# Decoder layer with 16 experts: the shared expert reads its turned input from the gate's copy

## The chip, the cores and the metric

The kernel runs on one core of a Trainium2 chip. The metric is the time of one execution on the device in microseconds, as the median of several runs.

## The reference

The layer is attention with a softmax over features, cross-attention over 1601 keys, and a mixture of 16 experts with a shared expert, each with a residual sum and a layer norm. The part at issue, for T = 2048 tokens of 256 features in float32:

```python
probs = jax.nn.softmax(xf @ gate_w.T, axis=-1)
top_w, top_idx = jax.lax.top_k(probs, 4)
top_w = top_w / jnp.sum(top_w, axis=-1, keepdims=True)
...
act = jax.nn.silu(h1) * h3            # 16 experts, hidden size 128
moe_out = jnp.einsum('ted,te->td', eout, combine)
shared = jax.nn.silu(xf @ sw1.T) * (xf @ sw3.T) @ sw2.T
return (moe_out + shared).reshape(bsz, seq_len, dim)
```

## The kernel before

The cross-attention runs in four chunks of 512 tokens. Behind each chunk the normed rows (x2) are turned into `x2T` for the gate's logits; rows of the first three chunks are scattered to `sorted_d` by expert while the next chunks are attended, and those of the last chunk in the expert stage. The expert stage is one list WORK of 95 tiles of 128 rows: 16 shared tiles and 79 expert tiles, in the order 6 shared, 6 expert, then 8 times a shared and an expert one, then experts with the last two shared tiles among them. Each tile passes through two turns of its rows (`turn_rows`), a copy to `xT_in` (`copy_rows`), two products (`inner`), the activation, its turn (`turn_act`) and a last product (`outer`); TensorE turns the rows of tile i + 3 just before the first products of tile i + 1. SyncE issues the loads of the expert tiles in the order of WORK, the first 14 places ahead of its loop. Both kinds of tile have their rows turned on TensorE.

Of the kernel before, what the change touches and what calls it, by code (L numbers as in the profile page):

```python
# [5 lines left out]
F32 = mybir.dt.float32  # L6
# [4 lines left out]
ALU = mybir.AluOpType  # L11
# [4 lines left out]
P = 128  # L16
# [86 lines left out]
WORK = mixed("s" * 6 + "e" * 6 + "se" * 8 + "e" * 42 + "s" + "e" * 11 + "s" + "e" * 12, _shared, _expert)  # L103
X_SLOTS = 18
X_SIGNALS = 12
CLEARED = 12
Y_SLOTS = 12
Y_SIGNALS = 6
# [30 lines left out]
def decoder_layer(nc, a, out):  # L139
    with ExitStack() as ctx:  # L140
# [7 lines left out]
        kparts_d = nc.dram_tensor("kparts_d", (LEVELS, DIM, KEYS), F32).ap()  # L148
        qparts_d = nc.dram_tensor("qparts_d", (LEVELS, DIM, SEQ), F32).ap()
        sorted_d = nc.dram_tensor("sorted_d", (SLOT_TILES * P, ROW), F32).ap()  # L150
        given_d = nc.dram_tensor("given_d", (SEQ * TOPK + X_SLOTS * P, DIM), F32).ap()
        order_d = [nc.dram_tensor(f"order_d{n}", (P, 2), I32).ap() for n in range(2)]
        ones_d = nc.dram_tensor("ones_d", (P, P), F32).ap()
# [112 lines left out]
        def r3(at, n):  # L266
# [18 lines left out]
        w_shared = sb("w_shared", [P, W_PARTS, DIM])  # L285
        x_in = sb("x_in", [P, X_SLOTS, ROW])
        xT_in = sb("xT_in", [P, 3, DIM])
        tanh_h = sb("tanh_h", [P, 2, HID])
        silu_h = sb("silu_h", [P, 2, HID])
        act_h = sb("act_h", [P, 2, HID])  # L290
# [7 lines left out]
            sb(name, [P, EXPERTS]) for name in ("last_of", "part_of_last", "match", "missing", "kept"))  # L298
        order_work = sb("order_work", [P, 16])
        needed, base = (sb(name, [P, TPC + 1, EXPERTS]) for name in ("needed", "base"))  # L300
        opened_now, late_ends, step_up, step_from, late_to, ups = (
            sb(name, [P, TPC, EXPERTS]) for name in ("opened_now", "late_ends", "step_up", "step_from", "late_to", "ups"))
        less_missing = sb("less_missing", [P, EXPERTS])
        tiles_of, ends, start, count, reach = (
            sb(name, [P, EXPERTS]) for name in ("tiles_of", "ends", "start", "count", "reach"))
# [3 lines left out]
        def sems(*names):  # L309
# [42 lines left out]
            "out_written")  # L352
        num_turned, rows_divided, attn_turned, half_attn_ready = sems(
            "num_turned", "rows_divided", "attn_turned", "half_attn_ready")
        vec_step = sem("vec_step")
        pool_step = sem("pool_step")

# [76 lines left out]
        IN_TURN = []  # L434
        for i in range(-AHEAD, len(WORK) + BEHIND):
            IN_TURN.extend(LAST.get(i, ()))
            if i + AHEAD < len(WORK):
                IN_TURN.append(("tile", i + AHEAD))

        def turn_bank(what, k):  # L440
# [3 lines left out]

        def shared_until(i):
            return sum(kind == "shared" for kind, _ in WORK[:i])

        def experts_until(i):
            return sum(kind == "expert" for kind, _ in WORK[:i])
# [52 lines left out]
        def _(sp):  # L502
# [152 lines left out]
            def name_tiles(v):  # L655
# [7 lines left out]
                for k in range(n):  # L663
                    tile_at[v + k] = got[k]

            def all_sorted(stage):
                for half in range(2):
                    sp.wait_ge(scattered[stage][half], 16 * TOPK * STAGE_HALF[stage])

            def load_tile(i):  # L670
                kind, v = WORK[i]
                if kind == "expert":
                    if v % EXPERT_LOAD == 0 and v:
                        name_tiles(v)
                    if v == 0:
                        for stage in range(STAGES - 1):
                            all_sorted(stage)
                    if v == FULL_FIRST:
                        all_sorted(STAGES - 1)
                    if v >= X_SLOTS:  # L680
                        sp.wait_ge(y_stored[v % Y_SIGNALS], 16 * ((v - X_SLOTS) // Y_SIGNALS + 1))
                    if v >= X_SIGNALS:
                        sp.wait_ge(ld_in[v % X_SIGNALS], 16 * (v // X_SIGNALS))
                    sp.dma_start(x_in[:, v % X_SLOTS, :],
                                 sorted_d.rearrange("(t p) n -> t p n", p=P)[bass.ds(tile_at[v], 1), :, :]
                                 .rearrange("o p n -> (o p) n")).then_inc(ld_in[v % X_SIGNALS], 16)

# [18 lines left out]
            for s in range(STEPS):  # L706
                G, kt = divmod(s, KT)
                if kt == 0 and 1 <= G and G + 3 < CHUNKS * GROUPS:
                    stack_queries(G + 3)
                if kt == MOVE_NUM_AT and G >= 1:  # L710
                    move_num(G - 1)
                if kt == MOVE_DEN_AT and G >= 1:
                    move_den(G - 1)
                    spread_den(G - 1)
                if kt == STACK_MAX_AT and G + 1 < CHUNKS * GROUPS:
                    stack_max(G + 1)
                if kt in (2, 9) and 0 <= 2 * (G - 1) + kt // 9 < len(CLEARS):
                    if G == 1 and kt == 2:
                        sp.wait_ge(cleared_rows, 2)
                    clear_sorted(2 * (G - 1) + kt // 9)  # L720
                if s == KT + 6:
                    load_shared()
                if s == STEPS - 3:
                    load_order(0)
                if s == STEPS - 1:
                    name_tiles(0)
                if s in LOADS_AT:
                    e = LOADS_AT[s]
                    if e < BELOW:
                        sp.wait_ge(ring_full, emptied(KT * G - 1, GROUP - 1))  # L730
                    else:
                        sp.wait_ge(pv_done, KT * (CHUNKS * GROUPS - 2))
                    load_expert(e)
# [245 lines left out]
        def _(act):  # L979
# [96 lines left out]
            def copy_x2T(c, k, n):  # L1076
                act.wait_ge(ring_full, n + 1)
                if c >= 1:
                    act.wait_ge(ring_full, extra_slot("logits", (c - 1, 1)) + 1)
                act.activation(x2T[:, k, :], ring(n), ACT.Copy).then_inc(ring_read, 1)  # L1080

            def copy_logits(c, half, n):
# [21 lines left out]

            def last_x2T(k):
                act.wait_ge(x2T_ready, k + 1)
                act.activation(x2T[:, k, :], turn_bank("x2T", k), ACT.Copy).then_inc(x2T_copied, 1)  # L1107

            def last_logits():
# [8 lines left out]
                               turn_bank("rank", 0)[:, 0:2 * TPC * EXPERTS], ACT.Copy).then_inc(rank_copied, 1)  # L1118

            def copy_rows(i):  # L1120
                act.wait_ge(xT_ready, i + 1)
                if i >= 3:
                    act.wait_ge(h_ready, i - 2)
                act.activation(xT_in[:, i % 3, :], turn_bank("tile", i)[:, 0:DIM], ACT.Copy).then_inc(xT_copied, 1)  # L1124
# [59 lines left out]
            for i in range(-AHEAD, len(WORK) + BEHIND):  # L1184
                if i == 0:
                    copy_attended()
                for what, k in LAST.get(i, ()):
                    if what == "x2T":
                        last_x2T(k)
                    elif what == "logits":  # L1190
                        last_logits()
                    elif what == "rank":
                        last_rank()
                if i == 8:
                    exp_gate(CHUNKS - 1)
                if i + 3 < len(WORK):
                    copy_rows(i + 3)
                if 0 <= i + 1 < WHOLE_SILU:
                    tanh(i + 1)
                elif WHOLE_SILU <= i + 1 < len(WORK):  # L1200
                    silu(i + 1)
                if 0 <= i - 1 < len(WORK):
                    copy_act(i - 1)
                if 0 <= i - 2 < len(WORK):
                    take_out(i - 2)
# [3 lines left out]
        def _(pe):  # L1209
# [338 lines left out]
            def turn_free(what, k):  # L1548
# [4 lines left out]
                    return  # L1553
                had, m = IN_TURN[n]
                if had == "tile":
                    pe.wait_ge(xT_copied, m + 1)
                elif had == "proj":
                    pe.wait_ge(co_read, GATE_FIRST + m + 1)
                elif had == "x2T":
# [6 lines left out]
            def turn_rows(i):  # L1566
                kind, v = WORK[i]
                turn_free("tile", i)
                if kind == "expert":
                    pe.wait_ge(ld_in[v % X_SIGNALS], 16 * (v // X_SIGNALS + 1))  # L1570
                    rows = x_in[:, v % X_SLOTS, :]
                else:
                    pe.wait_ge(x2_ready, v + 1)
                    rows = x_sb[:, v, :]
                for k in range(DK):
                    mm = pe.transpose(turn_bank("tile", i)[:, k * P:(k + 1) * P], rows[:, k * P:(k + 1) * P], ident[:, :])  # L1576
                mm.then_inc(xT_ready, 1)
# [20 lines left out]
            def inner(i):  # L1598
# [10 lines left out]
                            pe.wait_ge(ld_we[part], 16 * 3 * 4)  # L1609
                if i >= 2:  # L1610
                    pe.wait_ge(act_ready, i - 1)
                pe.wait_ge(xT_copied, i + 1)
                for k in range(DK):
                    mm = pe.matmul(bank(6 + i % 2)[:, 0:2 * HID], xT_in[:, i % 3, k * P:(k + 1) * P],  # L1614
                                   part_of(kind, v, k), start=(k == 0), stop=(k == DK - 1))
                mm.then_inc(h_ready, 1)

# [62 lines left out]
            for i in range(-AHEAD, len(WORK) + BEHIND):  # L1680
                if i == 0:
                    turn_attended()
                for what, k in LAST.get(i, ()):
# [6 lines left out]
                        last_logits()  # L1690
                    elif what == "rank":
                        last_ranks()
                if i + 3 < len(WORK):
                    turn_rows(i + 3)
                if i == -2:
                    turn_num()
# [11 lines left out]
        def _(dve):  # L1708
# [342 lines left out]
            def slots_last():  # L2051
# [9 lines left out]
                link(dve.tensor_tensor(  # L2061
                    by_step, by_step,
                    step_up[:, :, :].rearrange("p k (o e) -> p k o e", o=1).broadcast_to([P, n, n, EXPERTS]), ALU.mult))
                link(dve.tensor_reduce(ups[:, :, :], past.rearrange("p (k t) e -> p t e k", k=n), X, ALU.add))
                link(dve.scalar_tensor_tensor(out=late_to[:, :, :], in0=ups[:, :, :], scalar=float(P), in1=late_to[:, :, :],
                                              op0=ALU.mult, op1=ALU.add))
                link(dve.tensor_tensor(
                    hot, hot, late_to[:, :, :].rearrange("p t (o e) -> p t o e", o=1).broadcast_to([P, n, TOPK, EXPERTS]),
# [277 lines left out]
```

## Time and profile before

| what | value |
|---|---|
| time, median of 3 runs | 946.94 us (946.93 to 949.27) |
| profiled execution, its own time | 944.81 us |
| profiled execution, span | 943.0 us |
| TensorE (PE) busy | 894.4 us, 95% of the span |
| VectorE (DVE) busy | 712.2 us, 76% |
| ScalarE (ACT) busy | 665.7 us, 71% |
| GpSimd (POOL) busy | 302.4 us, 32% |
| chain that ended last, share of PE | 74% |

The span is what the profiler saw from the first to the last instruction. The chain that ended last is followed back from the end: at each step to what released it, or to the instruction ahead of it on its engine. The expert stage begins at about 755 us of the span.

### The profile page before, as it was taken

To read this page: it belongs to the slowest core of one execution; us is meant where nothing else is said; L and a number is where in the kernel's file an instruction comes from. 1 tells how busy PE (TensorE), PEld (TensorE's weight loads), DVE (VectorE), ACT (ScalarE), POOL (GpSimd) and SP (SyncE) were. 2 spreads that over 40 slices of the span, in tenths; PEclk is the share of its full clock that TensorE was granted. 3 is DMA by queue.
4 is the path that set the end of the run, shared out by engine and by line. 5 is a ranking of instruction groups with operands and counts; after the bars stand their busy time and mean duration, and the time that the engine had idled before them with its cause. 6 is when DMAs were issued, how large, how long until landed. Compare 5 with 4: busy or idle time off the path is not lost.

```text
span 943.0 us, 19243 instructions
## 1 busy us (share of the span) xinstructions
PE 894.4 (95%) x6843; PEld 513.2 (54%) x6843; DVE 712.2 (76%) x1142; ACT 665.7 (71%) x1487; POOL 302.4 (32%) x352
## 2 busy tenths in 40 slices
PE   9998999889999999999999999998999999999992
PEld 5776876434444444444444444444444277888871
DVE  5334779789999998898998898998988355411686
ACT  4433675238888888888888788887778946677762
POOL 1609896520000001020001020003442635775664
PEclk9999999869999999999999999999999999999997
DMA  9205946610534321011010011011343543455795
GB/s 326 81 1 120 137 127 123 128 54 11 158 107 145 96 65 30 8 25 31 8 30 25 9 25 30 8 27 47 111 125 114 164 125 110 144 153 175 261 306 178
DMA packets 69843, 93.09 MB, mean 99 GB/s; under 512 B 15255, under 2 KB 52633, under 8 KB 69687
## 3 DMA queue, kind: packets, MB, share of 16 engines
q1 hardware_dynamic: 62068, 70.06, 27.5%
q0 software_dynamic: 6928, 18.82, 5.5%
q10 hardware_dynamic: 752, 2.98, 1.8%
q8 instruction: 56, 0.92, 0.4%
q14 instruction: 39, 0.31, 0.1%
HBM read 50.34 MB, written 39.40 MB: 95 GB/s over the span
## 4 chain that ended last, share of the span: by engine, by line
PE 74%; DVE 12%; ACT 4%; issue 3%; DMA 3%; POOL 3%; SPq 0%; POOLq 0%; DVEq 0%; ACTq 0%
PE psum L1431 20%; PE psum L1339 16%; PE psum L1417 9%; DVE mpart L1788 8%; PE psum L1614 7%; PE psum L1632 3%; PE psum L1263 2%; PE psum L1358 2%; PE psum L1228 2%; PE psum L1391 2%; PE psum L1576 2%; ACT region L1169 2%; PE psum L1289 2%; PE psum L1453 1%; POOL x_rows L804 1%
## 5 line engine op out<-in xcount | busy, mean ns | idle before, releaser
L1169 ACT ACTIVATE region<-psum 128x512 f32<-128x512 f32 (+1 forms) x832 | 448.6, 609 | 99.2 <-PE psum L1417 85.0
L1788 DVE TENSOR_REDUCE mpart<-psum 128x2 f32<-128x1024 f32 x384 | 462.0, 1222 | 35.4 <-PE psum L1339 31.3
L1431 PE MATMUL psum<-region 128*32 128x256 f32 (+1 forms) x3120 | 250.1, 393 | 1.9
L1339 PE MATMUL psum<-kstack,qstack 63*128 63x512 f32 (+1 forms) x1024 | 216.0, 450 | 13.6 <-DVE mpart L1788 12.4
L1339 PEld LDWEIGHTS psum<-kstack,qstack 63*128 63x128 f32 x1024 | 90.1, 188 | 184.7 <-issue 129.2
L1417 PE MATMUL psum<-qstack,kstack 64*128 64x512 f32 (+1 forms) x832 | 175.6, 410 | 0.4 <-DMA qstack<-max_d 0.4
L1431 PEld LDWEIGHTS psum<-region 128*32 128x32 f32 (+1 forms) x3120 | 62.1, 108 | 111.3 <-issue 79.3
L1417 PEld LDWEIGHTS psum<-qstack,kstack 64*128 64x128 f32 (+1 forms) x832 | 111.7, 183 | 15.8 <-ACT region L1169 13.0
L920 POOL TENSOR_TENSOR attnT<-num_c,den_c 128x512 f32<-128x512 f32 x7 | 9.1, 1304 | 327.2 <-DMA den_c<-den_d 327.2
L862 POOL DMA_INDIRECT given_d<-y_out,x_in x79 | 77.8, 985 | 49.0 <-ACT y_out L1149 40.1
L1614 PE MATMUL psum<-w_all,xT_in 128*128 x316 | 82.6, 384 | 2.8 <-DVE act_h L2155 2.4
L2155 DVE SCALAR_TENSOR_TENSOR act_h<-silu_h,psum 128x128 f32<-128x128 f32 x95 | 27.1, 286 | 69.0 <-ACT silu_h L1129 68.1
L1614 PEld LDWEIGHTS psum<-w_all,xT_in 128*128 128x128 f32 x316 | 53.9, 190 | 8.9 <-issue 4.3
L825 POOL DMA_INDIRECT sorted_d<-x_rows,slots x48 | 47.4, 988 | 35.4 <-PE psum L1417 25.5
L1129 ACT ACTIVATE silu_h<-psum 128x128 f32<-128x128 f32 x85 | 23.6, 278 | 34.2 <-PE psum L1614 34.2
L1632 PE MATMUL psum<-w_all,actT 128*128 x158 | 47.5, 383 | 0.0
L1149 ACT ACTIVATE y_out<-psum,x_in 128x256 f32<-128x256 f32 x79 | 37.5, 474 | 7.8 <-PE psum L1632 0.3
L1124 ACT ACTIVATE xT_in<-psum 128x256 f32<-128x256 f32 x95 | 35.8, 379 | 8.2 <-PE psum L1576 8.1
L1041 ACT ACTIVATE region<-psum,small 128x64 f32<-128x64 f32 x128 | 28.0, 332 | 15.2 <-DVE small L1799 15.1
L1784 DVE TENSOR_REDUCE mpart<-psum 128x8 f32<-128x528 f32 x32 | 22.6, 708 | 12.0 <-PE psum L1339 10.5
L1358 PE MATMUL psum<-region 128*128 128x256 f32 x128 | 30.9, 384 | 0.0
L1576 PE MATMUL psum<-ident,x_in 128*128 128x128 f32 x158 | 30.3, 273 | 0.3 <-ACT x2T L1107 0.2
(285 smaller groups left out, 1002.4 us busy)
## 6 DMA issues: line engine op xcount, KB each, us to landing
x_in<-sorted_d SPq DMA_DIRECT2D x79, 129.0 KB, 2.6
sorted_d<-x_in SPq DMA_DIRECT2D x6, 1548.0 KB, 8.1
given<-given_d SPq DMA_DIRECT2D x16, 512.0 KB, 5.3
qstack<-qparts_d SPq DMA_DIRECT2D x96, 64.0 KB, 2.3
qparts_d<-region SPq DMA_DIRECT2D x8, 512.0 KB, 3.0
kparts_d<-region SPq DMA_DIRECT2D x4, 800.5 KB, 12.0
kstack<-kparts_d SPq DMA_DIRECT2D x6, 400.2 KB, 10.0
kstack<-kparts_d ACTq DMA_DIRECT2D x6, 400.2 KB, 14.2
```

The costliest lines, as they stand in the source:

```text
L825: pool.indirect_dma_start(out=sorted_d[:, :], out_offset=bass.IndirectOffsetOnAxis(ap=slots[:, t, j:j + 1], axis=0), in_=row, in_offset=No ...
L862: pool.indirect_dma_start(out=given_d[:, :], out_offset=bass.IndirectOffsetOnAxis(ap=x_in[:, v % X_SLOTS, DIM:DIM + 1].bitcast(I32), axis= ...
L1149: act.activation(y_out[:, v % Y_SLOTS, :], bank(2 + i % 2)[:, 0:DIM], ACT.Copy, scale=x_in[:, v % X_SLOTS, DIM + 1:DIM + 2]).then_inc(y_co ...
L1169: act.activation(prob[0:rows_of, s % 3, j, :], ring(n)[0:rows_of], ACT.Exp).then_inc(ring_read, 1)
L1339: mm = pe.matmul(bank(unit_bank(u) + side)[:, at * w:(at + 1) * w], qstack[rows_of, buffer(G), p, t * P:(t + 1) * P], kstack[rows_of, g * ...
L1358: mm = pe.matmul(bank(3)[:, 0:DIM], qsT[:, t % 2, f * P:(f + 1) * P], fold[:, f, :], start=(f == 0), stop=(f == SF - 1))
L1417: pe.matmul(ring(n)[0:r], kstack[rows, g * PAIRS + p, kt * P:kt * P + r], qstack[rows, buffer(G), p, :], start=True, stop=True).then_inc(r ...
L1431: mm = pe.matmul(bank(NUM_BANK)[VW * j:VW * (j + 1), q], vals[0:r, g, kt, j, :], prob[0:r, s % 3, j, q], start=(kt == 0 and half == 0), st ...
L1576: mm = pe.transpose(turn_bank("tile", i)[:, k * P:(k + 1) * P], rows[:, k * P:(k + 1) * P], ident[:, :])
L1614: mm = pe.matmul(bank(6 + i % 2)[:, 0:2 * HID], xT_in[:, i % 3, k * P:(k + 1) * P], part_of(kind, v, k), start=(k == 0), stop=(k == DK - 1))
L1632: pe.matmul(bank(2 + i % 2)[:, 0:DIM], actT[:, i % 2, :], part_of(kind, v, DK), start=True, stop=True).then_inc(y_done, 1)
L1788: dve.tensor_reduce(mpart[:, G % 2, qt, :, p, n], both, X, ALU.max).then_inc(max_read, 1)
```

## The change

The chunks of `x2T` of the first three chunks are stored to a DRAM tensor `x2T_d`. Shared tiles 0 to 11 are loaded from it, already turned, into a ring of two places, `xT_shared`; shared tiles 12 to 15 read `x2T` in place. Shared tiles have no row turns on TensorE and no copy on ScalarE any more. (The diff also puts one small VectorE result into an existing buffer in place of `ups`.)

```diff
@@ -148,6 +149,7 @@
         kparts_d = nc.dram_tensor("kparts_d", (LEVELS, DIM, KEYS), F32).ap()
         qparts_d = nc.dram_tensor("qparts_d", (LEVELS, DIM, SEQ), F32).ap()
         sorted_d = nc.dram_tensor("sorted_d", (SLOT_TILES * P, ROW), F32).ap()
+        x2T_d = nc.dram_tensor("x2T_d", (DIM, GATE_FIRST * P), F32).ap()
         given_d = nc.dram_tensor("given_d", (SEQ * TOPK + X_SLOTS * P, DIM), F32).ap()
         order_d = [nc.dram_tensor(f"order_d{n}", (P, 2), I32).ap() for n in range(2)]
         ones_d = nc.dram_tensor("ones_d", (P, P), F32).ap()
@@ -285,6 +287,7 @@
         w_shared = sb("w_shared", [P, W_PARTS, DIM])
         x_in = sb("x_in", [P, X_SLOTS, ROW])
         xT_in = sb("xT_in", [P, 3, DIM])
+        xT_shared = sb("xT_shared", [P, SHARED_SLOTS, DK, P])
         tanh_h = sb("tanh_h", [P, 2, HID])
         silu_h = sb("silu_h", [P, 2, HID])
         act_h = sb("act_h", [P, 2, HID])
@@ -434,7 +438,7 @@
         IN_TURN = []
         for i in range(-AHEAD, len(WORK) + BEHIND):
             IN_TURN.extend(LAST.get(i, ()))
-            if i + AHEAD < len(WORK):
+            if i + AHEAD < len(WORK) and WORK[i + AHEAD][0] == "expert":
                 IN_TURN.append(("tile", i + AHEAD))
 
         def turn_bank(what, k):
@@ -444,6 +448,13 @@
 
         def shared_until(i):
             return sum(kind == "shared" for kind, _ in WORK[:i])
+
+        SHARED_AT = {v: i for i, (kind, v) in enumerate(WORK) if kind == "shared"}
+
+        def x2T_moves(v):
+
+
+            return 16 * (CHUNKS - 1 + max(v + 1, SHARED_SLOTS))
 
         def experts_until(i):
             return sum(kind == "expert" for kind, _ in WORK[:i])
@@ -663,12 +674,30 @@
                 for k in range(n):
                     tile_at[v + k] = got[k]
 
+            def store_x2T(c):
+                sp.wait_ge(ring_read, extra_slot("x2T", (c, 1)) + 1)
+                sp.dma_start(x2T_d.rearrange("(k p) n -> p k n", p=P)[:, :, c * CHUNK:(c + 1) * CHUNK],
+                             x2T[:, :, :]).then_inc(x2T_moved, 16)
+
+            def load_x2T(v):
+
+
+                if v == 0:
+                    sp.wait_ge(x2T_moved, 16 * (CHUNKS - 1))
+                if v >= SHARED_SLOTS:
+                    sp.wait_ge(x2T_moved, x2T_moves(v - 1))
+                    sp.wait_ge(h_ready, SHARED_AT[v - SHARED_SLOTS] + 1)
+                sp.dma_start(xT_shared[:, v % SHARED_SLOTS, :, :],
+                             x2T_d.rearrange("(k p) n -> p k n", p=P)[:, :, v * P:(v + 1) * P]).then_inc(x2T_moved, 16)
+
             def all_sorted(stage):
                 for half in range(2):
                     sp.wait_ge(scattered[stage][half], 16 * TOPK * STAGE_HALF[stage])
 
             def load_tile(i):
                 kind, v = WORK[i]
+                if kind == "shared" and SHARED_SLOTS <= v < GATE_FIRST:
+                    load_x2T(v)
                 if kind == "expert":
                     if v % EXPERT_LOAD == 0 and v:
                         name_tiles(v)
@@ -720,6 +749,12 @@
                     clear_sorted(2 * (G - 1) + kt // 9)
                 if s == KT + 6:
                     load_shared()
+                for c in range(CHUNKS - 1):
+                    if s == CHUNK_STEPS * (c + 1) + (34 if c < CHUNKS - 2 else 23):
+                        store_x2T(c)
+                if s == STEPS - KT - 4:
+                    for v in range(SHARED_SLOTS):
+                        load_x2T(v)
                 if s == STEPS - 3:
                     load_order(0)
                 if s == STEPS - 1:
@@ -1077,6 +1112,7 @@
                 act.wait_ge(ring_full, n + 1)
                 if c >= 1:
                     act.wait_ge(ring_full, extra_slot("logits", (c - 1, 1)) + 1)
+                    act.wait_ge(x2T_moved, 16 * c)
                 act.activation(x2T[:, k, :], ring(n), ACT.Copy).then_inc(ring_read, 1)
 
             def copy_logits(c, half, n):
@@ -1104,6 +1140,7 @@
 
             def last_x2T(k):
                 act.wait_ge(x2T_ready, k + 1)
+                act.wait_ge(x2T_moved, 16 * (CHUNKS - 1))
                 act.activation(x2T[:, k, :], turn_bank("x2T", k), ACT.Copy).then_inc(x2T_copied, 1)
 
             def last_logits():
@@ -1118,7 +1155,7 @@
                                turn_bank("rank", 0)[:, 0:2 * TPC * EXPERTS], ACT.Copy).then_inc(rank_copied, 1)
 
             def copy_rows(i):
-                act.wait_ge(xT_ready, i + 1)
+                act.wait_ge(xT_ready, experts_until(i + 1))
                 if i >= 3:
                     act.wait_ge(h_ready, i - 2)
                 act.activation(xT_in[:, i % 3, :], turn_bank("tile", i)[:, 0:DIM], ACT.Copy).then_inc(xT_copied, 1)
@@ -1193,7 +1230,7 @@
                         last_rank()
                 if i == 8:
                     exp_gate(CHUNKS - 1)
-                if i + 3 < len(WORK):
+                if i + 3 < len(WORK) and WORK[i + 3][0] == "expert":
                     copy_rows(i + 3)
                 if 0 <= i + 1 < WHOLE_SILU:
                     tanh(i + 1)
@@ -1553,7 +1590,7 @@
                     return
                 had, m = IN_TURN[n]
                 if had == "tile":
-                    pe.wait_ge(xT_copied, m + 1)
+                    pe.wait_ge(xT_copied, experts_until(m + 1))
                 elif had == "proj":
                     pe.wait_ge(co_read, GATE_FIRST + m + 1)
                 elif had == "x2T":
@@ -1566,12 +1603,8 @@
             def turn_rows(i):
                 kind, v = WORK[i]
                 turn_free("tile", i)
-                if kind == "expert":
-                    pe.wait_ge(ld_in[v % X_SIGNALS], 16 * (v // X_SIGNALS + 1))
-                    rows = x_in[:, v % X_SLOTS, :]
-                else:
-                    pe.wait_ge(x2_ready, v + 1)
-                    rows = x_sb[:, v, :]
+                pe.wait_ge(ld_in[v % X_SIGNALS], 16 * (v // X_SIGNALS + 1))
+                rows = x_in[:, v % X_SLOTS, :]
                 for k in range(DK):
                     mm = pe.transpose(turn_bank("tile", i)[:, k * P:(k + 1) * P], rows[:, k * P:(k + 1) * P], ident[:, :])
                 mm.then_inc(xT_ready, 1)
@@ -1609,9 +1642,20 @@
                             pe.wait_ge(ld_we[part], 16 * 3 * 4)
                 if i >= 2:
                     pe.wait_ge(act_ready, i - 1)
-                pe.wait_ge(xT_copied, i + 1)
+                if kind == "expert":
+                    pe.wait_ge(xT_copied, experts_until(i + 1))
+                elif v < GATE_FIRST:
+                    pe.wait_ge(x2T_moved, x2T_moves(v))
+                else:
+                    pe.wait_ge(x2T_copied, DK)
                 for k in range(DK):
-                    mm = pe.matmul(bank(6 + i % 2)[:, 0:2 * HID], xT_in[:, i % 3, k * P:(k + 1) * P],
+                    if kind == "expert":
+                        columns = xT_in[:, i % 3, k * P:(k + 1) * P]
+                    elif v < GATE_FIRST:
+                        columns = xT_shared[:, v % SHARED_SLOTS, k, :]
+                    else:
+                        columns = x2T[:, k, (v - GATE_FIRST) * P:(v - GATE_FIRST + 1) * P]
+                    mm = pe.matmul(bank(6 + i % 2)[:, 0:2 * HID], columns,
                                    part_of(kind, v, k), start=(k == 0), stop=(k == DK - 1))
                 mm.then_inc(h_ready, 1)
 
@@ -1690,7 +1734,7 @@
                         last_logits()
                     elif what == "rank":
                         last_ranks()
-                if i + 3 < len(WORK):
+                if i + 3 < len(WORK) and WORK[i + 3][0] == "expert":
                     turn_rows(i + 3)
                 if i == -2:
                     turn_num()
```

## Rows read from the trace of the kernel before

**Rows 1.** Timeline, TensorE, 763 to 767 us: start, length, line, out<-in, count.

```profile
763.04 1.03 PE L1614 MATMUL psum<-w_shared,xT_in 128*128 128x256 f32 x4
...
764.23 1.03 PE L1614 MATMUL psum<-w_shared,xT_in 128*128 128x256 f32 x4
...
765.64 0.38 PE L1576 MATMUL psum<-ident,x_in 128*128 128x128 f32 x2
765.86 1.03 PE L1614 MATMUL psum<-w_shared,xT_in 128*128 128x256 f32 x4
766.73 0.27 PE L1622 MATMUL psum<-ident,act_h 128*128 128x128 f32 x1
...
767.27 0.38 PE L1576 MATMUL psum<-ident,x_in 128*128 128x128 f32 x2
```

**Rows 2.** DMA issues, 735 to 800 us: count, KB each, median us to landing.

```profile
x_in<-sorted_d SPq DMA_DIRECT2D x25, 129.0 KB, 2.1
```

**Rows 3.** Busy time by stretch: length, PE, PEld, DVE, ACT, POOL, clock, DMA, GB/s.

```profile
800.00:830.00 30.00, 30.00 (x168) 25.29 (x166) 10.59 (x43) 20.15 (x70) 21.55 (x23) 1.00 0.44 138
```

More of the change, by code:

```diff
@@ L105 @@
 X_SIGNALS = 12
+SHARED_SLOTS = 2
 CLEARED = 12
@@ L300, in decoder_layer @@
         needed, base = (sb(name, [P, TPC + 1, EXPERTS]) for name in ("needed", "base"))
-        opened_now, late_ends, step_up, step_from, late_to, ups = (
-            sb(name, [P, TPC, EXPERTS]) for name in ("opened_now", "late_ends", "step_up", "step_from", "late_to", "ups"))
+        opened_now, late_ends, step_up, step_from, late_to = (
+            sb(name, [P, TPC, EXPERTS]) for name in ("opened_now", "late_ends", "step_up", "step_from", "late_to"))
         less_missing = sb("less_missing", [P, EXPERTS])
@@ L354, in decoder_layer @@
             "num_turned", "rows_divided", "attn_turned", "half_attn_ready")
+        x2T_moved = sem("x2T_moved")
         vec_step = sem("vec_step")
@@ L2063, in slots_last @@
                     step_up[:, :, :].rearrange("p k (o e) -> p k o e", o=1).broadcast_to([P, n, n, EXPERTS]), ALU.mult))
-                link(dve.tensor_reduce(ups[:, :, :], past.rearrange("p (k t) e -> p t e k", k=n), X, ALU.add))
-                link(dve.scalar_tensor_tensor(out=late_to[:, :, :], in0=ups[:, :, :], scalar=float(P), in1=late_to[:, :, :],
+                link(dve.tensor_reduce(opened_now[:, :, :], past.rearrange("p (k t) e -> p t e k", k=n), X, ALU.add))
+                link(dve.scalar_tensor_tensor(out=late_to[:, :, :], in0=opened_now[:, :, :], scalar=float(P), in1=late_to[:, :, :],
                                               op0=ALU.mult, op1=ALU.add))
```

## The prediction

> In the expert stage TensorE sets the time: between 800 and 830 us it is busy for 30.00 of 30 us [rows 3]. A tile takes 1.63 us there (765.64 to 767.27), of which the two row turns take 0.22, from 765.64 to the first product at 765.86 [rows 1]. The change takes these turns away for 16 shared tiles, so it can return at most 16 x 0.22 = 3.5 us. The 16 copies on ScalarE go too, off the path.
>
> Against it stands a new chain on SyncE's queue. Shared tiles 2 to 5 are loaded each after the one before has landed and after the first product of the tile two before it. A landing takes about 2.1 us [rows 2], with semaphore and issue about 2.5. I estimate load 2 at 757.7 and load 3 at 760.2; the third item's product, which ends near 763.5 as now, releases load 4, which lands at 766.0 and releases load 5. The first expert load stands behind load 5 in program order. It goes out at about 766.3, where it went at 761.0, and lands at 768.8. TensorE wants those rows at 765.64 [rows 1]: it stalls to 768.8, 3.2 us later than before. The six tiles before it have their saving inside this figure; the ten shared tiles behind it return 2.2 us. Net: +1.0 us.
>
> In the mixed stretch an expert load again stands behind a shared load that waits for a product. TensorE wants the rows 0.54 + 1.63 + 1.41 = 3.6 us after that product [rows 1]; the two issues, register loads and landing need 3 to 4 us. Four or five such places cost me 0 to 2 us in all, say 0.9. The three stores of 512 KB in the attention stage I price at nothing, since they wait for nothing that TensorE waits for.
>
> The strongest way to the other side: the shared loads land in under 2 us and TensorE's stall shrinks to about 1 us, so that the saving wins and the kernel takes 944.9 us.
>
> I predict 948.8 us, with a range of 945.6 to 953.0; the chance of faster by over 0.3% is 0.09, of within 0.3% 0.50, and of slower by over 0.3% 0.41.

## The result and the profile after

| what | before | after |
|---|---|---|
| time, median of 31 runs each | 943.94 us (940.85 to 949.27) | 948.74 us (947.12 to 953.7) |
| ratio of after to before | | 1.0049, 95% interval 1.0039 to 1.0059 |
| span of the profiled execution | 943.0 us | 947.6 us |
| PE busy | 894.4 us | 892.6 us |
| ACT busy | 665.7 us | 660.3 us |

The kernel is slower by 0.49%, about 4.6 us (4.8 between the two medians), though TensorE and ScalarE have less to do. The removed copies show in the page's list of groups: 79 copies to `xT_in` where there were 95. The row turns of expert tiles, which were all but free of idle time before, now have 5.0 us of it. An idle time "<-DMA x_in" is a wait for rows that a load brings. The columns are busy us, mean ns of one, idle us just before them, and what ended it.

```profile
L1161 ACT ACTIVATE xT_in<-psum 128x256 f32<-128x256 f32 x79 | 29.9, 378 | 8.2 <-PE psum L1609 8.1
L1609 PE MATMUL psum<-ident,x_in 128*128 128x128 f32 x158 | 30.6, 276 | 5.0 <-DMA x_in<-sorted_d 4.7
```

The timeline of TensorE after the change, 763 to 774 us, answers to [rows 1]: start, length, line, names, count, and in brackets the idle time ahead of it.

```profile
763.56 1.03 PE L1658 MATMUL psum<-w_shared,xT_shared 128*128 128x256 f32 x4
764.43 0.27 PE L1666 MATMUL psum<-ident,act_h 128*128 128x128 f32 x1
764.54 0.60 PE L1676 MATMUL psum<-w_shared,actT 128*128 128x256 f32 x2
769.01 0.41 PE L1609 MATMUL psum<-ident,x_in 128*128 128x128 f32 x2 [3.87 <-DMA x_in<-sorted_d]
769.25 1.44 PE L1658 MATMUL psum<-w_shared,xT_shared 128*128 128x256 f32 x4
770.49 0.42 PE L1666 MATMUL psum<-ident,act_h 128*128 128x128 f32 x1
770.70 1.06 PE L1676 MATMUL psum<-w_shared,actT 128*128 128x256 f32 x2
771.55 0.64 PE L1609 MATMUL psum<-ident,x_in 128*128 128x128 f32 x2
771.98 1.61 PE L1658 MATMUL psum<-w_shared,xT_shared 128*128 128x256 f32 x4
773.42 0.27 PE L1666 MATMUL psum<-ident,act_h 128*128 128x128 f32 x1
...
774.19 1.03 PE L1658 MATMUL psum<-w_all,xT_in 128*128 x4
```

The fourth tile's products come sooner than before, 763.56 against 764.23. Then the queue of TensorE holds the turns of the first expert tile, and they wait for their rows until 769.01. Behind the wait every row is longer for a while: the turn of the activation takes 0.42 where it took 0.27, the last product 1.06 where it took 0.60. The busy time by stretch after the change (length, PE, PEld, DVE, ACT, POOL, granted clock, DMA share, GB/s) says why.

```profile
764.00:769.00 5.00, 1.13 (x6) 0.66 (x5) 3.33 (x13) 0.54 (x3) 1.04 (x1) 1.00 0.41 111
769.00:770.00 1.00, 0.99 (x5) 0.93 (x6) 0.00 (x0) 0.38 (x1) 0.00 (x0) 0.87 0.79 210
770.00:773.00 3.00, 3.00 (x10) 2.27 (x9) 1.77 (x6) 0.88 (x3) 0.00 (x0) 0.50 0.65 178
773.00:774.00 1.00, 1.00 (x7) 0.80 (x6) 0.58 (x3) 0.38 (x2) 0.42 (x1) 0.93 0.11 28
```

TensorE was busy for 1.13 of 5 us, and then it ran at a granted clock of 0.50, its lower level of 1.2 GHz, from about 769.7 to 773.1 us. The Trainium skill, "TensorE: Matmul & The Clock Gate", Part 1 on the clock gate, says that the default state is throttled, "and activity releases the throttle"; the trace agrees, 0.50 behind the near-idle stretch and 1.00 again under work.

SyncE's own queue after the change tells what held the rows (start, length from the first to the last issue, line, names, count).

```profile
757.77 8.51 SPq L690 DMA_DIRECT2D xT_shared<-x2T_d  x4
766.60 1.42 SPq L713 DMA_DIRECT2D x_in<-sorted_d  x3
```

Four shared loads go out over 8.5 us, at 757.77, 760.09, 763.69 and 765.91, and only behind them the first expert load, at 766.60; before the change it went at 761.00. The DMA issues after the change (count, KB each, median us to landing) answer to [rows 2]:

```profile
xT_shared<-x2T_d SPq DMA_DIRECT2D x12, 128.0 KB, 2.3
```

By the page "DMA: Bandwidth & Descriptors" of the Trainium skill, section on the anatomy of one DMA (written for transfers issued from GpSimd), a transfer costs a fixed 2.0 us and the bytes at 436 GB/s, an estimate of 2.3 us for 128 KB. The trace agrees with 2.3 us for loads issued from SyncE.

To set the kernels side by side I take the first products of tile 2, tile 7 (the first expert tile) and tile 95 (the last) in each trace. From tile 2 to tile 7 it took 11.37 us before (758.50 to 769.87) and 16.07 us after (758.12 to 774.19), 4.70 us more. From tile 7 to the last it took 152.28 us before (769.87 to 922.15) and 152.68 after (774.19 to 926.87), though ten turned tiles fewer lie in it. The second tile comes 0.38 us sooner, and what follows the last tile's first products is 0.12 us shorter. The stretch of [rows 3], 800 to 830 us, has lost its 100%, above all by one wait of 0.70 us for rows:

```profile
800.00:830.00 30.00, 29.20 (x158) 24.15 (x156) 10.92 (x43) 18.24 (x63) 21.12 (x22) 1.00 0.66 200
```

### The profile page after: what moved, and what is told of

Same layout as the page of the kernel before. It is cut to its first block, busy times and chain, and to the rows that moved or that the text cites. A ratio compares the mean times of both kernels' runs of the same rounds, so it can differ in the third digit from the quotient of the medians.

```text
span 947.6 us, 19161 instructions
## 1 busy us (share of the span) xinstructions
PE 892.6 (94%) x6811; PEld 511.0 (54%) x6811; DVE 712.6 (75%) x1142; ACT 660.3 (70%) x1471; POOL 303.0 (32%) x352
## 4 chain that ended last, share of the span: by engine, by line
PE 73%; DVE 12%; ACT 4%; DMA 4%; issue 4%; POOL 3%; SPq 0%; POOLq 0%; DVEq 0%; ACTq 0%
PE psum L1468 20%; PE psum L1376 16%; PE psum L1454 9%; DVE mpart L1832 8%; PE psum L1658 7%; PE psum L1676 3%; PE psum L1300 2%; PE psum L1395 2%; PE psum L1265 2%; PE psum L1428 2%; ACT region L1206 2%; PE psum L1326 2%; PE psum L1609 1%; PE psum L1490 1%; POOL x_rows L839 1%
## 5 line engine op out<-in xcount | busy, mean ns | idle before, releaser
L1161 ACT ACTIVATE xT_in<-psum 128x256 f32<-128x256 f32 x79 | 29.9, 378 | 8.2 <-PE psum L1609 8.1
```

## The experiments

Tiles are counted from 1 in the order of WORK; "tile 2 to 7" is the time from the first product of the second tile to that of the seventh, the first expert tile, in the one profiled execution of each kernel.

| kernel | ratio to before, 95% interval | tile 2 to 7, us | tile 7 to 95, us |
|---|---|---|---|
| before | | 11.37 | 152.28 |
| the change | 1.0049, 1.0039 to 1.0059 | 16.07 | 152.68 |
| first 14 places: all expert loads first | 1.0077, 1.0061 to 1.0093 | 18.13 | 152.97 |
| first 24 places: all expert loads first | 1.0112, 1.0096 to 1.0127 | 20.70 | 151.09 |
| the wait filled with work on TensorE | 1.0025, 1.0012 to 1.0038 | 14.52 | 152.88 |
| before, last four shared tiles in place | 0.9988, 0.9975 to 1.0001 | 11.34 | 152.11 |
| expert loads between the shared ones | 1.0014, 0.9999 to 1.0029 | 12.18 | 152.91 |
| the same, and in the mixed stretch | 0.9995, 0.9980 to 1.0009 | 12.27 | 151.68 |

### All expert loads of the first 14 places first

```diff
-            for i in range(LOADED_EARLY):
-                load_tile(i)
+            for wanted in ("expert", "shared"):
+                for i in range(LOADED_EARLY):
+                    if WORK[i][0] == wanted:
+                        load_tile(i)
```

> The changed kernel with one thing altered: among the first 14 places SyncE issues the seven expert loads ahead of the shared loads 2 to 6; later loads stay in the order of WORK. Theory A (the rows of the first expert tile stand behind the chain of four shared loads, TensorE idles 3.87 us and then runs at half clock): the first row turn comes at about 765.0 instead of 769.01, the fifth and sixth tile wait only for their own shared loads (first products at about 765.9 and 768.3), the clock stays full, and the kernel takes 3.5 to 4 us less than the changed one, within 0.2% of the kernel before. Theory B (the chain of shared loads itself is the cost, whatever is queued behind it): the two tiles wait as long as before and at most 1 us comes back, so the kernel stays 0.4 to 0.5% slower than the kernel before.

Neither came: it was slower than the change itself, 1.0077. SyncE's queue in this kernel:

```profile
759.36 4.37 SPq L713 DMA_DIRECT2D x_in<-sorted_d  x7
763.82 0.39 SPq L690 DMA_DIRECT2D xT_shared<-x2T_d  x1
```

And TensorE's timeline:

```profile
757.98 3.69 PE L1566 MATMUL psum<-wo_c,attnT 128*128 128x256 f32 x16
766.32 2.04 PE L1660 MATMUL psum<-w_shared,xT_shared 128*128 128x256 f32 x4 [4.64 <-DMA xT_shared<-x2T_d]
```

The expert loads wait in the queue for the scattered rows, so none goes before 759.36, and the seven issues take 4.37 us: the first four begin 0.51 to 0.55 us apart, and 1.42 us pass between the fourth (760.94) and the fifth (762.36), where the code loads the numbers of the next four tiles into registers. Shared load 2, which went at 757.77 with the change, now goes at 763.82, and the third tile waits 4.64 us for it. My expectation had left both out. What the run does show is that a wait of either kind of load holds whatever stands behind it: the stall moved from the first expert tile to the third shared tile with the order. Here the granted clock was 0.50 from the first row behind the wait on, until about 771.5 us, some 5 us in place of 3.4, so the stretch from tile 2 to 7 holds a larger price of the clock as well.

### All expert loads of the first 24 places first

The same edit with `LOADED_EARLY = 24`.

> As the kernel with the early expert loads first, but over the first 24 places: all twelve expert loads of them are issued ahead of every waiting shared load, in the mixed stretch too. Theory A (program order on SyncE is the cost everywhere): no row turn waits for a load, the stalls of 0.16 and 0.70 us in the mixed stretch go as well, and the kernel takes about 1 us less than with the first 14 places reordered, that is 1 to 2 us less than the kernel before. Theory B (the mixed stretch is bound by the shared loads' own landing or by VectorE): the same time as with the first 14 places reordered, within 0.3 us at the last tile's first product.

It was the slowest, 1.0112. Twelve expert issues now stand ahead of the shared loads:

```profile
757.49 7.86 SPq L713 DMA_DIRECT2D x_in<-sorted_d  x12
765.45 37.99 SPq L690 DMA_DIRECT2D xT_shared<-x2T_d  x10
```

The third tile waits 6.70 us instead of 4.64. The dose fits the cause: five issues more, 2.1 us more wait. Its 20.70 us from tile 2 to 7 are not all due to that: in this execution the granted clock was 0.50 from 755 to 757 us too, and the second tile's products took 1.80 us instead of 1.03. Behind the seventh tile this kernel is 1.9 us quicker than the one with 14 places (151.09 against 152.97 us). About 1.2 us of it arise at the 20th tile, ahead of which the kernel with 14 places waits 0.94 us for rows and this one for none; the rest lies in waits that differ between any two executions.

### The wait filled with work

```diff
+FILLERS = 30
...
                 turn_free("tile", i)
+                if v == 0:
+                    for _ in range(FILLERS):
+                        pe.transpose(turn_bank("tile", i)[:, 0:P], ident[:, :], ident[:, :])
                 pe.wait_ge(ld_in[v % X_SIGNALS], 16 * (v // X_SIGNALS + 1))
```

> The changed kernel with 30 additional row turns of the identity on TensorE just ahead of the first expert tile's turns, about 3.3 us of work inside the 3.87 us wait, into the bank that the turns write over. Nothing else is altered and the load lands when it did. Theory A (the wait lets the granted clock fall to 0.50 for about 4 us, which costs 1.6 us beyond the wait itself): the clock stays at 1.00, the first expert tile's turns still come at about 769.0, the seventh tile's first product comes at about 772.6 instead of 774.19, and the kernel takes about 1.5 us less than the changed one. Theory B (the slow rows behind the wait have another cause, or the 1.6 us are taken back later): no gain, 0.4 to 0.5% slower than the kernel before.

TensorE's timeline in this kernel:

```profile
763.34 3.44 PE L1609 MATMUL psum<-ident 128*128 128x128 f32 x30
767.37 0.44 PE L1613 MATMUL psum<-ident,x_in 128*128 128x128 f32 x2 [0.59 <-DMA x_in<-sorted_d]
767.65 1.03 PE L1662 MATMUL psum<-w_shared,xT_shared 128*128 128x256 f32 x4
768.51 0.27 PE L1670 MATMUL psum<-ident,act_h 128*128 128x128 f32 x1
768.62 0.60 PE L1680 MATMUL psum<-w_shared,actT 128*128 128x256 f32 x2
```

Its busy time by stretch behind the wait:

```profile
767.00:771.00 4.00, 3.63 (x20) 2.95 (x21) 1.94 (x7) 1.66 (x6) 0.00 (x0) 1.00 0.64 181
```

The rows of the first expert tile came no sooner: their turns start 10.88 us behind the second tile's products (756.49 to 767.37), as with the change (758.12 to 769.01, 10.89). But the clock stayed at 1.00 and the activation's turn took 0.27. Tile 2 to 7 took 14.52 us, 1.55 less than with the change. So 1.55 us of the loss is the half clock that follows the wait. In time the kernel took 1.0025 (1.0012 to 1.0038) against 1.0049 (1.0039 to 1.0059), a gain of the same sign and of 2.3 us by the ratios; theory A holds.

### The last four shared tiles in place alone

The kernel before, with only this part of the change:

```diff
-                pe.wait_ge(xT_copied, i + 1)
+                if turned(i):
+                    pe.wait_ge(xT_copied, turned_until(i + 1))
+                else:
+                    pe.wait_ge(x2T_copied, DK)
...
+                    columns = (xT_in[:, i % 3, k * P:(k + 1) * P] if turned(i)
+                               else x2T[:, k, (v - GATE_FIRST) * P:(v - GATE_FIRST + 1) * P])
```

> The kernel before with one part of the change: only the last four shared tiles read x2T in place; the twelve others are turned as before, and there is no store to DRAM and no load from it. Theory A (each turn left out gives back its 0.22 us): 0.9 us less than the kernel before, a ratio of 0.999. Theory B (the saving is taken back at the next expert tile, whose first product waits for the owner numbers or for VectorE instead): less than 0.4 us at the last tile's first product, a ratio of 1.000.

The ratio, 0.9988 (0.9975 to 1.0001), can't tell the theories apart. The trace speaks for B as its expectation put it: from tile 7 to the last it took 152.11 us against 152.28, 0.17 returned of 0.88. Part of it can be seen being taken back, in this kernel's timeline behind shared tile 12:

```profile
803.42 1.03 PE L1626 MATMUL psum<-w_shared,x2T 128*128 128x256 f32 x4
...
804.83 0.38 PE L1583 MATMUL psum<-ident,x_in 128*128 128x128 f32 x2
805.41 1.13 PE L1626 MATMUL psum<-w_all,xT_in 128*128 x4 [0.20 <-issue]
```

The expert tile at 805.41 is one of those ahead of which TensorE's queue loads the numbers of four owners. Its products come 1.99 us behind the shared tile's, where the kernel before has 1.63 (805.23 to 806.86): 0.36 us of the 0.44 just gained is lost. At the expert tile behind shared tile 14, which also loads owners, 0.31 is lost in the same way. So of the first 0.44 us nothing is left at the 27th tile, which comes 0.07 us later than before, counted from tile 7. At the 84th tile this kernel is 0.53 us behind the kernel before. That it ends 0.17 us ahead comes from waits near the end, for VectorE above all: the kernel before waits 1.14 us ahead of its 85th tile, and this one doesn't. Such waits fall elsewhere in every trace and shift it by up to 1.5 us, so the two tiles with owner numbers are the evidence here, and not the 0.17.

### Expert loads between the shared loads

```diff
+EARLY_ORDER = (0, 1, 2, 3, 6, 7, 8, 4, 9, 5, 10, 11, 12, 13)
...
-            for i in range(LOADED_EARLY):
+            for i in EARLY_ORDER:
                 load_tile(i)
```

> The changed kernel with one thing altered, the order in which SyncE issues the first 14 loads: shared 2 and 3, then expert loads 0 to 2, shared 4, expert 3, shared 5, expert 4 and 5, shared 6, expert 6. So no expert load stands behind shared load 4 or 5, and no shared load stands behind the wait for the scattered rows that holds all expert loads until about 760 us and behind seven issues of 0.63 us each, which put shared load 2 back from 757.77 to 763.82 when all expert loads went first. Theory A (program order on SyncE): the third tile comes as in the changed kernel, the first row turn at about 765.0, the fifth and sixth tile at about 766.0 and 768.3, the clock stays at or close to 1.00, and the kernel takes about 3.5 us less than the changed one, a ratio to the kernel before of 1.000 to 1.002. Theory B (two places and a landing of 2.2 us for each load bound the first six tiles in any order): the sixth tile's first product stays later than 770.5 and the ratio at 1.004 or above.

The places 0 to 5 are the six shared tiles, 6 to 11 expert tiles. The first three expert loads now stand ahead of the last two shared loads of that group; the expectation's "no expert load stands behind shared load 4 or 5" is true of these three, while the fourth goes behind shared load 4. SyncE's queue in this kernel:

```profile
756.51 2.84 SPq L691 DMA_DIRECT2D xT_shared<-x2T_d  x2
759.69 1.42 SPq L714 DMA_DIRECT2D x_in<-sorted_d  x3
762.44 0.39 SPq L691 DMA_DIRECT2D xT_shared<-x2T_d  x1
763.02 0.33 SPq L714 DMA_DIRECT2D x_in<-sorted_d  x1
764.72 0.38 SPq L691 DMA_DIRECT2D xT_shared<-x2T_d  x1
```

And TensorE's timeline:

```profile
763.72 0.38 PE L1610 MATMUL psum<-ident,x_in 128*128 128x128 f32 x2
764.83 1.10 PE L1659 MATMUL psum<-w_shared,xT_shared 128*128 128x256 f32 x4 [0.73 <-DMA xT_shared<-x2T_d]
...
766.98 1.10 PE L1659 MATMUL psum<-w_shared,xT_shared 128*128 128x256 f32 x4 [0.28 <-DVE act_h L2200]
...
769.05 1.13 PE L1659 MATMUL psum<-w_all,xT_in 128*128 x4 [0.20 <-DVE act_h L2200]
```

Its busy time by stretch:

```profile
764.00:769.00 5.00, 3.83 (x19) 2.80 (x18) 4.76 (x19) 1.78 (x7) 1.44 (x2) 1.00 0.56 146
769.00:773.00 4.00, 3.70 (x21) 3.08 (x22) 1.30 (x5) 2.18 (x6) 3.77 (x4) 1.00 0.31 95
```

The turns of the first expert tile wait for nothing, the fifth tile waits 0.73 us for its own shared load, and the clock stays at 1.00. Tile 2 to 7 took 12.18 us, 3.89 less than with the change, and the kernel is back at 1.0014 (0.9999 to 1.0029), clear of the change's 1.0049. All transfers, waits and products of the change are still there; only the order of issue is another. Theory A holds. What the ring of two and the landings cost by themselves is what is left against before in this stretch, 0.81 us with the saved turns inside.

### The same order in the mixed stretch

```diff
-LOADED_EARLY = 14
+LOADED_EARLY = 24
+EARLY_ORDER = (0, 1, 2, 3, 6, 7, 8, 4, 9, 5, 10, 11, 13, 12, 15, 14, 17, 16, 19, 18, 21, 20, 23, 22)
...
-            for i in range(LOADED_EARLY):
+            for i in EARLY_ORDER:
                 load_tile(i)
```

> As the kernel with the expert loads placed between the shared ones, and in the mixed stretch each shared load is issued just behind the expert load that followed it. Theory A (the same cause on a small scale in the mixed stretch): the row turns there wait for no load, the stalls of 0.16 and 0.70 us are gone, the last tile's first product comes 0.8 to 1.2 us sooner than with the first 14 places alone, a ratio of 0.999 to 1.001. Theory B (these stalls are hidden by VectorE's wait at the sixteenth tile or given back later): no more than 0.3 us sooner.

From tile 7 to the last it took 151.68 us against 152.91, 1.23 less, as theory A had it; but the intervals of the two ratios overlap (0.9995 and 1.0014), and in the trace of the kernel with the first 14 places alone the turns wait for no rows in the mixed stretch either, with the order there as in the change. Only 0.3 us of the 1.23 is gained between the seventh and the 24th tile, and most of the rest behind the 88th, in waits for VectorE. So the cause of the waits in the mixed stretch is not shown. What they cost can be read: from the 19th to the 20th tile's first products, where the change waits 0.70 us for rows, it lost 0.96 us against the kernel before, and the two kernels with merged orders lost 0.08 and 0.00. A ring of more than two places wasn't tried.

## Why the prediction was right on the time and short of the loss

The forecast was 948.8 us and the measured median 948.74, against 943.94 before. That closeness flatters the reasoning: the forecast started from a median of 946.94 and asked for 1.9 us more, and the change costs 4.6 to 4.8. So the hit on the time is luck: the median before, of 3 runs, was 3.0 us above the one of 31. The likeliest outcome named, a time within 0.3% (chance 0.50), did not come; slower by over 0.3% (0.41) did.

Tiles are counted from 1 in their order of work: the first six are shared tiles, the seventh is the first expert tile.

**The main cause: expert loads behind shared loads in SyncE's program order.** With the change the first expert load went out at 766.60 us instead of 761.00, behind four shared loads that each wait for the landing before and for a product of TensorE. TensorE waited 3.87 us for those rows, and then ran at a granted clock of 0.50 for about 3.4 us. From the second tile's first product to the seventh tile's it took 16.07 us, and 11.37 before. With the change whole and only the order of the first 14 places of loads altered, so that the first three expert loads stand ahead of the last two of the four shared loads, 3.89 of these 4.70 us came back, and the ratio to the kernel before fell from 1.0049 to 1.0014 (0.9999 to 1.0029). With all expert loads put first instead, it rose to 1.0077, since the third shared tile then waited 4.64 us behind them. The prediction had this mechanism and its size: it said that TensorE would stall until 768.8, and the turns started at 769.01.

**The step that failed first: the stall was priced as its length.** "It stalls to 768.8, 3.2 us later than before" was taken as the whole cost. But the sixth tile came 4.34 us later by the clock of the trace where the fifth had come 3.39 later. At the granted clock of 0.50 (1.2 GHz) it took 0.85 us from the start of a last product to the start of the next turn (770.70 to 771.55), and 0.43 before (768.69 to 769.12). With 3.44 us of idle turns put into the wait, the rows came no sooner, the clock stayed at 1.00, and from the second to the seventh tile it took 1.55 us less. So 1.55 us is the price of the clock, and the prediction had nothing for it. Set together: 3.87 of wait and 1.55 of clock, less 0.44 for the two shared tiles whose turns fell in this stretch before and less 0.36 for a wait that only the kernel before had there, make 4.62 of the 4.70 us.

**The step that failed next: "the ten shared tiles behind it return 2.2 us".** From the seventh tile to the last the kernel took 152.28 us before and 152.68 after, so nothing came back. The prediction had set 0.9 us of waits for rows in the mixed stretch, where shared and expert tiles take turns, against the 2.2, and those were there, 0.16 and 0.70 us; the other 1.7 us is the miss. The two traces show where most of it went. Each turn left out did return about its 0.22 us, at ten places, 2.2 us in all. But at some tiles TensorE waits for something that comes no sooner, and there it was given back. These rows are of the kernel after: the products of the 16th tile, the turns that stand ahead of the 20th tile's products, and the products of the 72nd. In brackets stands the idle time ahead and what ended it; "issue" is time in which nothing that the profile shows was waited for.

```profile
794.34 1.13 PE L1658 MATMUL psum<-w_all,xT_in 128*128 x4 [1.10 <-DVE act_h L2199]
801.47 0.41 PE L1609 MATMUL psum<-ident,x_in 128*128 128x128 f32 x2 [0.70 <-DMA x_in<-sorted_d]
887.30 1.13 PE L1658 MATMUL psum<-w_all,xT_in 128*128 x4 [0.23 <-issue]
```

- The 16th tile waits for VectorE in both kernels, and its first product comes 3.23 us behind the one of the tile ahead, where it was 2.81: 0.42 us lost. The same step is lost in all six kernels that leave out the turns of the shared tiles up to there (0.42 or 0.43), and not in the one that keeps them (0.02).
- The 18th, 26th and 72nd tile are expert tiles behind a shared one, ahead of which TensorE's queue loads the owner numbers of four tiles. They come 0.21, 0.26 and 0.39 us later behind the tile ahead than before, 0.86 in all. With only the last four shared tiles' turns left out of the kernel before, 0.36 and 0.31 us were lost at the 26th and 72nd. That the loading of the numbers is what they wait for fits the place and the code; no run has it alone.
- The 20th tile, with the wait of 0.70 us for rows, lost 0.96 us; that is the 0.9 of the prediction.

So the wait for VectorE and the owner tiles make 1.28 of the 1.7 us, which the prediction had no term for. The other 0.4 lies in smaller steps and in the waits for VectorE at the last eleven tiles, which shift by up to 1.5 us between executions; it stays open. A stretch that is 100% busy is not one in which each instruction left out is time gained.

**What was right.** The bound on the saving, 16 times 0.22 us, 3.5 us in all, was too small to pay for the stall and the slow rows behind it. The landing of a shared load was taken as about 2.1 us and measured 2.3; two loads of which one waits for the other's landing were set 2.5 us apart and went 2.32 and 2.22 us apart. The stores in the attention stage were priced at nothing, and nothing of them is seen: the last products there began at 754.32 us after and at 754.49 before, and with the expert and shared loads of the first 24 places issued in a merged order the kernel, stores included, took 0.9995 (0.9980 to 1.0009) of the time before. A cost small enough to hide behind the saving is not ruled out. The rival, landings under 2 us that let the saving win, did not occur; its 944.9 us does not follow from its own terms either, since a stall of 1 us less 2.2 us makes 945.7.

## What to carry to other kernels

When loads are moved into a queue that serves other loads, walk the queue in program order and write a time beside each wait: a load that waits for a product or for a landing holds all behind it, and here that, not the transfer, was the cost. Reversing the order is not the cure if the other kind of load waits too; the loads have to be merged by the time at which each can go. Price a wait of some us on a busy TensorE with the slow rows behind it: here 3.87 us of wait cost another 1.55. And count the saving of an instruction left out only up to the next one that waits for something else, for another engine's result above all.

## What the runs showed of the hardware

- The granted clock was still 1.00 during the wait of 3.87 us and 0.50 only when TensorE was at work again, from about 0.7 us after its first turns on, for about 3.4 us. 30 turns of the identity inside the wait kept it at 1.00 throughout. Behind the wait of 4.64 us, in the kernel with all expert loads first, it was 0.50 from the first product on, for about 5 us: the price behind a wait is not one fixed number.
- Expert loads, whose address comes from a register, each took SyncE 0.33 to 0.37 us by their own row, but began 0.51 to 0.55 us apart when several stood in a row, and 1.42 us passed where the numbers of four more tiles were loaded into registers in between: 4.37 us for seven. The queue of issues is a resource of its own: seven of them cost more than one landing of 128 KB, 2.3 us.
